# Softplus arguments made and read in other slots and PSUM banks of a graph layer with a state-space scan

**Profiler page.** One profiled execution on the slowest core, in us unless ns is written; L12 is line 12 of the kernel. 1 busy time (PEld: TensorE's weight loads), 2 busy tenths in 40 slices (PEclk: granted clock), 3 DMA queues, 4 the chain that ended last, 5 costly groups with the idle time before them and its releaser, 6 DMA issues.

```text
span 4829.0 us, 86880 instructions
## 1 busy us (share of the span) xinstructions
PE 4376.5 (91%) x22400; PEld 3684.8 (76%) x22400; DVE 4096.5 (85%) x5136; ACT 3499.2 (72%) x9388; POOL 3822.3 (79%) x3211
## 2 busy tenths in 40 slices
PE   7999999999999999999999999999999999999865
PEld 6877777777777777777777777787777777777754
DVE  5048988898898889889888889888888988888898
ACT  2057877777787777778777778777777877777785
POOL 1048888888888888888888888888888888888887
PEclk9999999999999999999999999999999999999975
DMA  6443433344343334433333433333343433334200
GB/s 229 164 147 116 138 115 114 120 131 137 116 130 119 110 123 136 137 116 126 122 110 116 144 129 124 122 119 114 119 145 122 129 119 114 117 125 145 90 1 5
DMA packets 311109, 585.93 MB, mean 121 GB/s; under 512 B 34736, under 2 KB 34992, under 8 KB 309968
## 3 DMA queue, kind: packets, MB, share of 16 engines
q1 hardware_dynamic: 310480, 578.99, 36.9%
HBM read 562.08 MB, written 16.78 MB: 120 GB/s over the span
## 4 chain that ended last, share of the span: by engine, by line
PE 56%; issue 13%; POOL 12%; DVE 9%; ACT 8%; DMA 1%; DVEq 1%; ACTq 0%; POOLq 0%; SPq 0%
PE g L1060 20%; PE y L1080 9%; POOL bx L453 9%; PE m L1163 6%; PE m L1118 6%; PE m L1190 6%; DVE hx L846 5%; ACT hx L599 2%; PE m L1208 2%; DVE pr L855 2%; ACT bc L726 2%; POOL pr L468 2%; PE m L1223 1%; PE m L1139 1%; PE m L1108 1%
## 5 line engine op out<-in xcount | busy, mean ns | idle before, releaser
L846 DVE TENSOR_TENSOR_SCAN hx<-hx,bx 128x512 f32<-128x512 f32 x2048 | 2494.4, 1218 | 176.2 <-ACT hx L599 175.8
L453 POOL TENSOR_TENSOR bx<-du,bc 128x1024 f32<-128x1024 f32 x1024 | 2420.2, 2364 | 145.7 <-DVE hx L846 119.6
L1060 PE MATMUL g<-adj_sb,sup_sb 128*128 128x256 f32 x8192 | 1958.0, 386 | 2.1 <-DVE x1n L835 1.1
L599 ACT ACTIVATE hx<-delta,a_neg 128x256 f32<-128x256 f32 x4096 | 1789.6, 469 | 66.2
L1060 PEld LDWEIGHTS g<-adj_sb,sup_sb 128*128 128x128 f32 x8192 | 1529.7, 194 | 215.0 <-issue 20.9
L855 DVE TENSOR_TENSOR pr<-hx,bc 128x512 f32<-128x512 f32 x2048 | 1377.3, 673 | 79.8 <-PE y L1080 79.7
L1080 PE MATMUL y<-ident,pr 128*128 128x128 f32 x5632 | 798.5, 286 | 137.7 <-POOL pr L468 55.6
L1080 PEld LDWEIGHTS y<-ident,pr 128*128 128x128 f32 x5632 | 696.6, 148 | 251.4 <-POOL pr L468 79.6
L468 POOL TENSOR_TENSOR pr<-pr 128x512 f32<-128x512 f32 x640 | 821.7, 1284 | 9.6 <-DVE pr L855 9.4
L595 ACT ACTIVATE state<-hx 128x2 f32<-128x2 f32 x2044 | 336.3, 165 | 456.2 <-DVE pr L855 455.8
L1190 PE MATMUL m<-xc,wc 128*128 128x256 f32 x2048 | 485.9, 380 | 2.8 <-ACT delta L685 2.8
(11 more groups left out here) (96 smaller groups left out, 3154.2 us busy)
## 6 DMA issues: line engine op xcount, KB each, us to landing
adj_sb<-adj_g SPq DMA_DIRECT2D x1024, 256.0 KB, 2.8
sup_sb<-support SPq DMA_DIRECT2D x1024, 256.0 KB, 3.3
delta<-x_tok SPq DMA_DIRECT2D x16, 512.0 KB, 3.9
support<-ysb SPq DMA_DIRECT2D x16, 512.0 KB, 2.9
xin<-x_fm SPq DMA_DIRECT2D x32, 256.0 KB, 2.6
out<-ob SPq DMA_DIRECT2D x32, 256.0 KB, 2.0
bc<-w_in_t SPq DMA_DIRECT2D x2, 2048.0 KB, 11.2
bx<-w_out SPq DMA_DIRECT2D x2, 1024.0 KB, 9.4
```

The source lines that it names most:

```text
L453: pool.tensor_tensor(bx[:, k:k + 2, :].rearrange("p s (a t) -> p (s a) t", a=2), v, bc[:, 0, np_:np_ + 2, :].rearrange("p s (a t) -> p (s ...
L599: ins = act.activation(hx_bank[i % HX_RING][:, a * T:(a + 1) * T], delta[:, d, :], ACT.Exp, scale=a_neg[:, n:n + 1])
L846: dve.tensor_tensor_scan(hx, hx, bx[:, i % BX_RING, :], 0.0, ALU.mult, ALU.add).then_inc(scan_done, 1)
L1060: ins = pe.matmul(g_bank[:, f * T:(f + 1) * T], sup_sb[:, r % RING, kt % KL * F + f * P:kt % KL * F + (f + 1) * P], adj_sb[:, r % RING, kt ...
```

**Starting point.**

- median of 3 runs: 4824.42 us (4821.22 to 4829.73)
- the profiled execution: 4830.82 us, span 4829.0 us
- mean granted TensorE clock: 0.948 of full speed
- TensorE matmul busy: 4376.5 us, 91%
- VectorE busy: 4096.5 us, 85%
- GpSimd busy: 3822.3 us, 79%
- ScalarE busy: 3499.2 us, 72%
- DMA queue 1: 36.9% of 16 engines' span

**Reference program.**

```python
x = x + adj @ (layernorm(x) @ weight) + bias
h = layernorm(x) @ W_fc1.T + b_fc1                       # 8192 x 512
u, z = split(h @ W_in.T)                                 # 8192 x 1024 each
u = silu(causal_conv(u, 4 taps) + conv_b)
dt, B, C = split(u @ W_xproj.T)                          # 32, 16, 16 columns
delta = softplus(dt @ W_dt.T + b_dt)                     # 8192 x 1024
# for each of 1024 channels and 16 states, over a row axis that carries the state:
hs = exp(delta * A) * hs + (delta * u) * B
y = sum over states of hs * C
y = (y + u * D) * silu(z)
x = x + (y @ W_out.T) @ W_fc2.T + b_fc2
```

**Patch.** The four argument products are made in slots 50, 51, 14 and 17 (before 48, 1, 5 and 15; the first of each, and now the second too, belong to the chunk ahead), into banks 0, 1, 1, 0 (before 0, 1, 1, 1). ScalarE reads each out in a slot of its own (AT_DTREAD) under a semaphore of its own, apart from the rest of the softplus. The third argument product now waits for the store of the out product, the fourth for the normalised input, and the out product no longer waits for the third argument's read; instead its first parts wait for three gates, since the transpose back of group 2 now uses bank 1. The residual copy (hold) goes from slot 11 to slot 14 of ScalarE, the store from 13 to 12, and the reads of raw u, convolution and z by one slot or two. Other slots move by one.

```diff
     return 0 if n in (G_MEAN, G_VAR) else (n + (n < G_BC)) % 2
 
 
-DT_BANK = (0, 1, 1, 1)
-Y_BANK = (1, 0, 0, 0)
+DT_BANK = (0, 1, 1, 0)
+Y_BANK = (1, 0, 1, 0)
 O_BANK = 1
 
 
 SUM_AT = (6, 6, 8, 8, 10, 10, 10, 10)
 HALVE_LAG = 5
 AT_YCOPY = 3
-AT_YBACK = (38, 39, 3, 6)
+AT_YBACK = (38, 39, 3, 5)
 AT_SKIP = (39, 40, 4, 7)
 AT_OUT = (7, 8, 9, 10)
-AT_STORE = 13
+AT_STORE = 12
 AT_GEND = 7
 AT_GREAD = 10
 AT_G = 12
 AT_MEAN = 11
 AT_VAR = 14
 AT_RSTD = 15
-AT_XN = 16
-AT_U = (18, 20, 23, 26)
+AT_XN = 17
+AT_HOLD = 14
+AT_U = (19, 20, 23, 26)
 AT_C = (22, 25, 28, 31)
 AT_Z = (29, 32, 34, 35)
+AT_UREAD = (20, 22, 25, 28)
+AT_CREAD = (24, 27, 30, 33)
+AT_ZREAD = (31, 34, 36, 36)
 AT_SILU = 37
-AT_XP = 42
-AT_XD = 46
-AT_SPLIT = 47
-
-
-AT_DT = (48, 1, 5, 15)
-AT_SP = (49, 2, 8, 17)
-AT_FIX = (52, 5, 11, 20)
-AT_ADD = (54, 7, 13, 22)
-
-
-BC_SEQ = sorted([(np_ + 55 + 3 * w, w, np_) for np_ in range(PAIRS) for w in range(2)])
+AT_XP = 43
+AT_XD = 47
+AT_SPLIT = 48
+
+
+AT_DT = (50, 51, 14, 17)
+AT_DTREAD = (51, 53, 15, 18)
+AT_SP = (51, 1, 16, 24)
+AT_FIX = (54, 4, 19, 27)
+AT_ADD = (56, 6, 21, 29)
+
+
+BC_SEQ = sorted([(np_ + 56 + 3 * w, w, np_) for np_ in range(PAIRS) for w in range(2)])
 BC_ORDER = [(np_, w) for _, w, np_ in BC_SEQ]
 BC_AT = [at for at, _, _ in BC_SEQ]
...
             def pieces(s, h, i):
 
-                if i == AT_MEAN:
+                if i == AT_HOLD:
 
...
                 for g in range(E // 2):
-                    if i == AT_U[g] + 1:
+                    if i == AT_UREAD[g]:
...
+                read_dt(s, h, 0, i)
+                read_dt(s, h, 1, i)
                 cut_off(s, h, 0, i)
                 softplus(s, h, 0, i)
 
-            def softplus(s, h, g, i):
-
-                if i == AT_SP[g]:
-
-
-                    c = count(s, h, 3 * E, 6 * g)
+            def read_dt(s, h, g, i):
+
+                if i == AT_DTREAD[g]:
                     act.wait_ge(dt_mm, count(s, h, E // 2, g + 1))
                     for a in range(2):
                         e = 2 * g + a
                         act.activation(delta[:, e, :], m_bank[DT_BANK[g]][:, a * T:(a + 1) * T], ACT.Identity,
-                                       bias=cols[:, C_BDT + e:C_BDT + e + 1]).then_inc(sp_act, 1)
-                    act.wait_ge(sp_act, c + 2)
+                                       bias=cols[:, C_BDT + e:C_BDT + e + 1]).then_inc(x_read, 1)
+
+            def softplus(s, h, g, i):
+
+                if i == AT_SP[g]:
+
+
+                    c = count(s, h, 2 * E, 4 * g)
+                    act.wait_ge(x_read, count(s, h, E, 2 * g + 2))
                     again = not (isinstance(s, int) and s == 0 and h == 0 and g == 0)
                     if again:
                         act.wait_ge(sp_dve, count(s, h, E, 2 * g))
...
@@ -1089,30 +1103,25 @@
                     if following:
                         pe.wait_ge(z_raw, count(s, h, E, E + 6))
                     else:
-                        pe.wait_ge(sp_act, count(s, h, 3 * E, 3 * E - 4))
+                        pe.wait_ge(x_read, count(s, h, E, 6))
                 elif k == 1:
                     if following:
                         pe.wait_ge(z_raw, count(s, h, E, 2 * E))
                     else:
-                        pe.wait_ge(y_done, count(s, h, E // 2, 0))
-                elif k == 2:
-                    if following:
-                        pe.wait_ge(bc_done, count(s, h, 2 * PAIRS, 4 * PAIRS))
-                    else:
-                        pe.wait_ge(y_done, count(s, h, E // 2, 2))
+                        pe.wait_ge(x_read, count(s, h, E, E))
+                elif following:
+                    pe.wait_ge(bc_done, count(s, h, 2 * PAIRS, 4 * PAIRS - 3 + k))
                 else:
-                    pe.wait_ge(y_done, count(s, h, E // 2, 3))
+                    pe.wait_ge(y_done, count(s, h, E // 2, 2))
                 for a in range(2):
                     for b in range(T // P):
                         at = a * T + b * P
                         ins = pe.transpose(m_bank[Y_BANK[k]][:, at:at + P], ysb[:, 2 * k + a, b * P:(b + 1) * P], ident[:, :])
                 ins.then_inc(y_back, 1)
 
-            def out_product(s, h, j, following=True):
-
-                pe.wait_ge(y_done, count(s, h, E // 2, j + 1))
-                if j == 0 and following:
-                    pe.wait_ge(sp_act, count(s, h, 3 * E, 3 * E + 14))
+            def out_product(s, h, j):
+
+                pe.wait_ge(y_done, count(s, h, E // 2, max(j + 1, 3)))
...
-                if i == AT_DT[0]:
-                    dt_product(s, h, 0)
+                for g in range(2):
+                    if i == AT_DT[g]:
+                        dt_product(s, h, g)
                 for g in range(E // 2):
                     if i == AT_U[g]:
                         if g == 0:
                             pe.wait_ge(ln_xn, count(s, h, 1, 1))
                             if not (isinstance(s, int) and s == 0 and h == 0):
-                                pe.wait_ge(sp_act, count(s, h, 3 * E, -4))
+                                pe.wait_ge(x_read, count(s, h, E, -2))
+                        elif g == 1 and not (isinstance(s, int) and s == 0 and h == 0):
+                            pe.wait_ge(x_read, count(s, h, E, 0))
                         elif g > 1:
                             pe.wait_ge(u_raw, count(s, h, E, 2 * g))
...
-            def dt_product(s, h, g, before=True):
+            def dt_product(s, h, g, before=True, following=True):
 
                 if g == 0:
                     pe.wait_ge(xd_read, count(s, h, 1, 1))
                     if not (isinstance(s, int) and s == 0 and h == 0):
                         pe.wait_ge(y_done, count(s, h, E // 2, -2))
-                elif g == 1:
-                    pe.wait_ge(bc_done, count(s, h, 2 * PAIRS, 2 * PAIRS - 1))
-                elif g == 3 and before:
-                    pe.wait_ge(o_free, count(s, h, 1, 0))
-                else:
-                    pe.wait_ge(sp_act, count(s, h, 3 * E, 6 * g - 4))
+                elif g == 2:
+                    if before:
+                        pe.wait_ge(o_free, count(s, h, 1, 0))
+                    else:
+                        pe.wait_ge(bc_done, count(s, h, 2 * PAIRS, 2 * PAIRS - 1))
+                elif g == 3:
+                    if following:
+                        pe.wait_ge(ln_xn, count(s, h, 1, 2))
+                    else:
+                        pe.wait_ge(y_done, count(s, h, E // 2, 0))
                 for a in range(2):
                     e = 2 * g + a
                     ins = pe.matmul(m_bank[DT_BANK[g]][:, a * T:(a + 1) * T], wdt[P - R:P, e * P:(e + 1) * P],
@@ -1214,9 +1230,8 @@
                 np_, w = BC_ORDER[n]
                 if n == 0:
                     pe.wait_ge(split, count(s, h, SPLITS, SPLITS))
-                elif n == 1:
-                    pe.wait_ge(sp_act, count(s, h, 3 * E, 2))
-                else:
+                    pe.wait_ge(x_read, count(s, h, E, 4))
+                elif n > 1:
                     pe.wait_ge(bc_done, count(s, h, 2 * PAIRS, n - 1))
                 for a in range(2):
                     row = w * NS + 2 * np_ + a
```

More of the change, by code:

```diff
@@ L293, in graph_mamba_program @@
         split = sem("split")
+        x_read = sem("x_read")
         sp_act = sem("sp_act")
@@ L487, in softplus @@
                     pool.wait_ge(sp_dve, count(s, h, E, 2 * g + 2))
-                    pool.wait_ge(sp_act, count(s, h, 3 * E, 6 * g + 6))
+                    pool.wait_ge(sp_act, count(s, h, 2 * E, 4 * g + 4))
                     pool.tensor_tensor(dl, dl, spl[:, :], ALU.add).then_inc(sp_pool, 1)
@@ L616, in pieces @@
                     if not (isinstance(s, int) and s == 0 and h == 0):
-                        act.wait_ge(sp_dve, count(s, h, E, -3))
+                        act.wait_ge(sp_dve, count(s, h, E, -5))
                     act.activation(sq[:, :, :], xc[:, :, :], ACT.Square).then_inc(ln_sq, 1)
@@ L636, in pieces @@
                                            bias=bcin[:, e:e + 1]).then_inc(u_raw, 1)
-                    if i == AT_C[g] + 1:
+                    if i == AT_CREAD[g]:
                         act.wait_ge(p_mm, count(s, h, GROUPS, G_C[g] + 1))
@@ L642, in pieces @@
                                            bias=cols[:, C_CONVB + e:C_CONVB + e + 1]).then_inc(u_conv, 1)
-                    if i == AT_Z[g] + 1:
+                    if i == AT_ZREAD[g]:
                         act.wait_ge(p_mm, count(s, h, GROUPS, G_Z[g] + 1))
@@ L692, in softplus @@
                     act.activation(spa[:, :], x2, ACT.Abs).then_inc(sp_act, 1)
-                    act.wait_ge(sp_act, c + 3)
+                    act.wait_ge(sp_act, c + 1)
                     act.activation(spa[:, :], spa[:, :], ACT.Exp, scale=-1.0).then_inc(sp_act, 1)
-                    act.wait_ge(sp_act, c + 4)
+                    act.wait_ge(sp_act, c + 2)
```

(10 more changed lines are left out.)

**Predicted.** TensorE was taken to bound the kernel where the change acts; two thirds of 6.5 us per chunk, 4.2 us in 31 chunks, gave 130 us off 4824: 4695 us expected, between 4620 and 4785.

**After the run.** Run time went down by 3.6%.

The changed kernel takes 4653.35 us (median of 4 runs, 4647.82 to 4654.98) against 4825.96 us before (4821.22 to 4829.73): a ratio of 0.9641, 95% interval 0.9624 to 0.9657. That is 172.6 us, or 5.6 us for each of 31 chunks.

What follows compares the result with a forecast made beforehand.

Steps and rivals of the forecast that it cites:

- The main cause: Out product behind the third softplus argument's read: 124.6 us over 31 chunks, 4.0 us each, which the change takes off.
- Its price on TensorE: At the out product: 3.81 us idle plus about 3 us lost to lower clock, some 6.5 us per chunk in all.
- The estimate for the clock: Out product's matmuls: 24 of 32 run at the lower granted clock, estimated 3 us lost per chunk besides the idle.
- the discount: Per chunk, only two thirds of 6.5 us come back, 4.2 us, as VectorE and GpSimd set the pace in stretches.
- The waits that were not added: Behind the out product, VectorE's 4.7 us for the mean and ScalarE's 5.4 us for the store overlap it; should shrink.
- The way to the other side: TensorE stops 4 us at the argument product awaiting normalised input, its clock falls: about 4855 us; slower given 0.10.
- The third product's wait for the store: New wait of the third argument product for the store; may hold TensorE for a microsecond.

**Why the prediction was right.**

**The main cause** is that TensorE's out product no longer stands behind the read of the third softplus argument. Before, both used the same PSUM bank, the argument came first, and TensorE stood 124.6 us in 31 chunks until ScalarE had read it. A wait added to the changed kernel, which did nothing but start the out product late again, brought the time from 4653.35 to 4880.68 us. In the kernel before, the third argument product moved behind the out product, and the fourth two slots on into the other bank, with their reads and softplus and nothing else, brought 4829.92 us down to 4595.84 us, and the out product waited for nothing. The cause is shown from both sides.

**Its price on TensorE was read correctly.** The prediction added 3.8 to 4.0 us of idle per chunk and an estimated 3 us for matmuls at a lower clock. After the change the out product's idle is 1.7 us in all, and its recorded busy time is 238.2 us against 313.3 before: 4.0 us and (313.3 - 238.2) / 31 = 2.4 us per chunk. The estimate for the clock was a little high, and did not follow from its reading: 24 out matmuls at the lower clock, as it had it, would lose 5.7 us at the 1.89 us that eight of them lose. In the chunk of the lines below eight took 3.78 us instead of 1.89 and the next sixteen only 4.31 instead of 3.62. The lines of the kernel before:

```profile
2024.37 4.31 PE L1118 MATMUL m<-uraw,wo 128*128 128x256 f32 x16
```

```profile
L1118 PE MATMUL m<-uraw,wo 128*128 128x256 f32 x1024 | 313.3, 466 | 124.6 <-ACT delta L685 124.6
```

and after:

```profile
L1127 PE MATMUL m<-uraw,wo 128*128 128x256 f32 x1024 | 238.2, 380 | 1.7 <-DVE uraw L888 1.7
```

The granted clock of these stretches went from 0.81 and 0.71 to 1.00. The Trainium skill, in "PSUM — Partial Sum Buffer", section "Engine vs sequencer instructions", says that TensorE's matmuls start and complete in program order; the trace agrees, as no matmul ran in the 3.81 us before the out product.

**The step that failed is the discount.** The prediction let only two thirds of 6.5 us come back, because VectorE and GpSimd have stretches of their own in which they set the pace (it wrote 4.2 us; two thirds of 6.5 are 4.3). That is not what held the gain down. With the late start put back alone, TensorE lost 5.65 us of idle (176.9 us in all against 1.7) and 2.19 us of slower matmuls (306.0 against 238.2) per chunk, together 7.84, and the kernel took 7.33 us more: nearly all of it reached the time. Moving the two argument products alone gave back 234 us, 7.6 us per chunk and more than the whole 6.5 (where the last 1.1 us come from was not taken apart). The other engines did not hide the delay, since VectorE itself stood behind the out product: with the late start put back, it waited 2.45 us for the sums and 4.38 us for the out product's end in one chunk.

What reduced 234 us to 173 were other parts of the change. ScalarE's reads of u, convolution and z came one slot later; the prediction said that they may hold TensorE for a microsecond, but put nothing for it into its sum. With them put back alone the kernel took 4605.14 us, 48 us (1.5 us per chunk) less than with the whole change. The front of the next chunk (x_proj, its read, the first argument, the spread of B and C) came one or two slots later; the prediction did not name it. With it put back alone the kernel took 4612.10 us, 41 us less. The two prices come to 89 us, while all that the change has beyond the two moved products costs 58 us; whether they overlap, or another part of the change gives something back, is not shown. So it is partly luck that the forecast of 4695 us came within 42 us: a discount that was not there stood in for costs that were left out.

**The waits that were not added, rightly.** ScalarE's 5.4 us per chunk ahead of the residual copy was longer than TensorE's own wait. It was no cost of its own to be added: with the copy alone back in its early slot the changed kernel took 4657.78 us, no more than the noise above 4653.35, and the kernel before with only the two argument products moved, at 4595.84 us the fastest of all, still had 103.2 us of that wait (160.5 before). So this wait followed from the late out product only in part; what the copy's late slot would bring to that kernel was not run. VectorE's wait for the mean did follow from it: 146.9 us before, 11.3 us in that kernel.

**The way to the other side did not come about.** The prediction's strongest way to a slower kernel had TensorE stop 4 us per chunk at the argument product that waits for the normalised input. The wait exists, but takes 19.1 us in 31 chunks, 0.6 us each. The third product's wait for the store, another of those that the prediction put at up to a microsecond, takes 4.9 us in the whole run.

**What to carry to other kernels.**

Of several long waits in one stretch, look for the one on the engine whose work the others wait for; here the 124.6 us on TensorE were the cause, VectorE's 146.9 us followed from them, and of ScalarE's 160.5 us, the longest of the three, 103.2 us still stood in the fastest kernel. When a product has to wait only until an earlier product in the same bank has been read, try the earlier one behind it: that move, with the one that makes room for it, was worth 234 us, 4.8%. A read moved later to save its own engine's wait has to be held against the product that needs it next: with the reads in their early slots ScalarE waited 118.9 us for the convolution, and the kernel that moved them away from that wait was 48 us slower.

**What the runs showed of the hardware that was not expected.**

The length of the idle did not set what was lost to the clock afterwards. In the kernel before, after 3.81 us of idle, the eight matmuls behind it took 3.78 us and some of the next sixteen were slow as well (4.31 us). In the changed kernel with the third argument product put back ahead of the out product, after 4.38 us of idle, the eight took 3.58 us and the next sixteen their full-speed 3.62. In the changed kernel with the out product alone made late, after 5.22 us, they took 3.78 and 3.62. These are single chunks; over the run the out product's recorded busy time was 75.1, 58.8 and 67.8 us above the 238.2 us of the changed kernel, for 124.6, 140.7 and 176.9 us of idle. The Trainium skill, in "TensorE: Matmul & The Clock Gate", Part 1, names 2.4 and 1.2 GHz as the two states of its clock; the rows agree, 3.78 us being twice 1.89.
